# A two-stage convolution kernel on Trainium2: loads moved to ScalarE's queue, and two blocks made one

## The chip, the cores and the metric

The kernel runs on all 8 cores of one Trainium2 chip (trn2). Each core works on one image of the batch, with no exchange between cores. The metric is the device time of the slowest core in microseconds (us). Engines are named as in the profile: PE is TensorE's matmul, PEld its weight load, DVE is VectorE, ACT is ScalarE, POOL is GpSimd, SP is SyncE; "SPq" and "ACTq" are the instruction queues of SP and ACT, from which DMAs are issued.

## The reference

x has shape (8, 64, 256, 256), and C = 256 hidden channels lie between two 1x1 convolutions:

```python
x = conv(x, w_in)  + b_in              # 1x1, 64 -> 256 channels
xf = rfft2(x in 8x8 patches) * fft_filter[channel]
x = irfft2(xf)                         # a circular 8x8 convolution within each patch
x = depthwise_conv(x, w_dw, 7x7) + b_dw
x = gelu(x, exact)
x = conv(x, w_out) + b_out             # 1x1, 256 -> 64 channels
```

All in float32. The kernel multiplies in PE's reduced float32 form and keeps the accuracy by splitting operands in a high and a low part: hi*hi + hi*lo + lo*hi.

## The kernel before

The filter and the 7x7 taps of a channel are both linear and together reach from one 8x8 patch to a 14x14 area, so each channel has one "composite" matrix that takes the 64 pixels of a patch to the area. The kernel has three stages.

**Stage one** (`conv_in_beside_composites`, its own block, lines 170 to 396). PE alternates, in a list `steps` that is written out once and walked by all engines, between "sets" (the first 1x1 convolution for one column of patches of a 16-row strip; 16 strips of 16 sets, 256 sets) and "units" (the making of composites; 136 units). SP loads x, stores the hidden strips 0 to 14 to DRAM (`hidden`, L186, eight pieces for each strip, a strip's pieces during the next strip) and the composites (`composites`, L216). The last strip stays in SBUF (`h_last`). The last steps are the last unit and sets 254 and 255. Then SP waits until every store has landed (L218 to L221), and the block ends for all engines.

**Stage two** (`composites_applied_then_conv_out`, a second block from L496, up to L767). 64 groups of GRP = 4 channels. For each group k:

- SP loads the hidden values of the four channels, `load_h` (L515, 960 KB, 128 partitions, H_SLOTS = 3 buffers), and their composites, `load_e` (L510, 196 KB, 64 partitions, E_SLOTS = 3 buffers). A load of h waits until DVE is done with the buffer's last group (`h_lo`), a load of e until DVE has split its last group (`e_lo`).
- ACT casts the composites to their high part, four casts for each group (L662), two groups ahead: the casts of group k+2 lie between the four GELUs of group k. The GELU of a channel (L683) reads PSUM when PE has done the channel's pair (`mm_done`) and writes `g`, which has two buffers: at the first channel of group k ACT waits until all stores of group k-2 have landed (`g_stored`, `direct_put`).
- DVE makes, for each channel, the high part of h (L759), one of the four low parts of the next group's composites (L732) and the low part of h (L767). It may run four channels ahead of PE (V_SLOTS).
- PE does two channels at a time ("a pair", 72 matmuls in 64-row tiles, L600; two pairs for each group) when their low parts are there and PSUM is free: it has four channel buffers, so a pair needs the GELUs of the pair two before it.
- SP stores: `store_g` puts each channel's part for the start of stage three directly into SBUF (L523, four DMAs, one after each GELU), then five DMAs to DRAM (L528, 924 KB in all).
- POOL copies the last strip's part of each group into its h buffer (L711).

What sets the order is SP's one list:

```python
for k in range(GROUPS):
    if k + H_SLOTS - 1 < GROUPS:
        load_h(k + H_SLOTS - 1)      # group k+2
    if k + E_SLOTS < GROUPS:
        load_e(k + E_SLOTS)          # group k+3
    store_g(k)                       # waits for the group's four GELUs
```

So the loads of h for group k+2 and of e for group k+3 are issued when the five stores of group k-1 have been issued, and these wait for the GELUs of group k-1. Ahead of the loop SP issues h0, e0, b_in, b_dw, e1, h1, e2, w_out, b_out (L553 to L561). At the start of the block DVE zeroes PSUM borders, borders of `ehi` (L739 to L742) and of hi and lo, POOL borders of `elo` (L717 to L720); PE and ACT wait for all 14 (`zero`).

**Stage three** (same block, L635 to L703 and L769 to L780). The second 1x1 convolution in 128 steps, on GELU values from `direct` and from DRAM (`graw`).

Of the kernel before, what the change touches and what calls it, by code (L numbers as in the profile page):

```python
# [29 lines left out]
PATCH = 8  # L30
# [39 lines left out]
def conv_in_beside_composites(nc, sems, x, w_in_t, filt_t, wdw_t, cos_c, tap_c, e_dram, h_dram, h_last):  # L70
# [60 lines left out]
    with ExitStack() as ctx:  # L131
# [7 lines left out]
        stage = n_.sbuf("stage", [128, E_SLOTS, RUN])  # L139
        whi, wlo = n_.sbuf("w_hi", [128, C]), n_.sbuf("w_lo", [128, C])  # L140
        xs = n_.sbuf("xs", [128, 2, BLK_Y, HW])
        xsplit = n_.sbuf("xsplit", [128, 2, HALVES, SETS, PX])
        h_first = n_.sbuf("h_first", [128, C, BX])
# [16 lines left out]

        raw = h_last[:].rearrange("p c b -> p (c b)")
# [8 lines left out]
        block = ctx.enter_context(nc.Block())  # L170

        @block.sync
        def _(sp):
# [8 lines left out]
            def store(u, piece):  # L182
                for done in ev:
                    sp.wait_ge(done, (u + 1) * SETS // 2)
                c0, c1 = piece * C // PIECES, (piece + 1) * C // PIECES
                sp.dma_start(h_view[u, :, c0 // GRP:c1 // GRP, :],  # L186
                             hs[u % 2][:, c0:c1, :].rearrange("p (g j) b -> p g (j b)", j=GRP)
                             ).then_inc(h_stored[u % 2], DMA)
# [13 lines left out]
            for kind, a in steps:  # L202
                if kind == "set":
# [3 lines left out]
                    if u and m in STORE_AT:  # L207
                        store(u - 1, STORE_AT.index(m))
                else:
# [8 lines left out]
            for k in range(E_SLOTS):  # L218
                sp.wait_ge(e_stored[k], DMA * len(range(k, 2 * PARTS * PAIRS, E_SLOTS)))
            for k in range(2):  # L220
                sp.wait_ge(h_stored[k], DMA * PIECES * len(range(k, STRIPS - 1, 2)))  # L221

        @block.tensor
        def _(pe):
# [94 lines left out]
        @block.scalar  # L319
        def _(act):  # L320
# [24 lines left out]
        @block.gpsimd  # L345
        def _(pool):
            nc.gpsimd.memset(raw[:, int(cuts[3]):int(cuts[5])], 0.0).then_inc(raw_zero, 1)

        @block.vector
        def _(dve):  # L350
# [46 lines left out]


def composites_applied_then_conv_out(nc, sems, b_in_r, b_dw_r, e_dram, h_dram, h_last, w_out_t, b_out_c, g_dram, y):
# [52 lines left out]
    NB = 8  # L452
    with ExitStack() as ctx:
# [5 lines left out]
        direct = o.sbuf("direct", [128, KH, DIRECT, TY - 1, TX])  # L459
        mem = ExitStack()  # L460
        n = Stage(nc, sems, mem, "sp")
        b_in, b_dw = n.sbuf("b_in", [128, C]), n.sbuf("b_dw", [128, C])
        eraw = n.sbuf("eraw", [128, E_SLOTS, SPREAD, GRP, SPREAD])
        ehi = n.sbuf("ehi", [128, E_SLOTS, 2, GRP, E_ROWS, BLK_X])
        elo = n.sbuf("elo", [128, E_SLOTS, 2, GRP, E_ROWS, BLK_X])
        h = n.sbuf("h", [128, H_SLOTS, BY, GRP, BX])
        hi, lo = n.sbuf("hi", [128, V_SLOTS, BY, ROW]), n.sbuf("lo", [128, V_SLOTS, BY, ROW])
        g = n.sbuf("g", [128, 2, GRP, TY, TX])
        mem.close()
        ghi = o.sbuf("ghi", [128, HI_SLOTS, KH, TY - 1, BX])  # L470
        graw = o.sbuf("graw", [128, SLOTS, KH, LOAD, TY - 1, TX])

# [5 lines left out]
        zero = n.sem("zero")  # L478
# [17 lines left out]
        block = ctx.enter_context(nc.Block())  # L496
# [9 lines left out]
        @block.sync  # L506
        def _(sp):
            def load_e(k):
                wait(sp, e_lo, 4 * (k - E_SLOTS + 1))
                sp.dma_start(eraw[64:128, k % E_SLOTS].rearrange("p r c x -> p (r c x)"), e_dram[k]  # L510
                             ).then_inc(e_loaded[k % E_SLOTS], DMA)

            def load_h(k):
                wait(sp, h_lo, GRP * (k - H_SLOTS + 1))
                sp.dma_start(h[:, k % H_SLOTS, 0:STORED].rearrange("p y j b -> p (y j b)"),  # L515
                             h_dram[k].rearrange("p y j b -> p (y j b)")).then_inc(h_loaded[k % H_SLOTS], DMA)

            def store_g(k):
# [33 lines left out]

            load_h(0)  # L553
            load_e(0)
            for t, src in ((b_in, b_in_r), (b_dw, b_dw_r)):
                sp.dma_start(t[:], src.to_broadcast([128, C])).then_inc(b_loaded, DMA)
            load_e(1)
            load_h(1)
            load_e(2)
# [26 lines left out]
        @block.tensor  # L586
        def _(pe):
# [19 lines left out]
            pe.wait_ge(zero, 14)  # L607
# [48 lines left out]
        @block.scalar  # L656
        def _(act):
# [7 lines left out]
            AHEAD = E_SLOTS - 1  # L665

            act.wait_ge(zero, 14)
            for k in range(AHEAD):
                for part in range(4):
                    composite_hi(k, part % 2, 1 - part // 2)  # L670
            act.wait_ge(b_loaded, 2 * DMA)
            for c in range(C):
# [3 lines left out]
                if j == 0:  # L676

# [27 lines left out]
        @block.gpsimd  # L705
        def _(pool):
            def put_last(k):
# [3 lines left out]
                nc.gpsimd.tensor_copy(h[:, k % H_SLOTS, STORED], h_last[:, k * GRP:(k + 1) * GRP, :]).then_inc(h_put, 1)  # L711

            put_last(0)
            pool.wait_ge(h_put, 1)

            for t in (elo,):
                nc.gpsimd.memset(t[0:64, :, :, :, SPREAD:E_ROWS], 0.0).then_inc(zero, 1)  # L717
                nc.gpsimd.memset(t[64:128, :, :, :, 0:PATCH], 0.0).then_inc(zero, 1)
# [133 lines left out]
```

## Time and profile before

| what | us |
|---|---|
| median of 3 runs (lowest to highest) | 1398.76 (1388.18 to 1400.52) |
| the profiled execution, its own time | 1381.39 |
| its span, slowest core (core 5) | 1379.6 |
| spans of the 8 cores | 1363.3 to 1379.6 |
| PE busy (85% of the span) | 1167.4 |
| DVE busy (68%) | 931.3 |
| ACT busy (54%) | 738.2 |
| POOL busy (2%) | 23.0 |
| DMA moved 320.24 MB, mean | 232 GB/s |

The span runs from the first to the last instruction of the slowest core; the profiled execution's own time is 1.8 us more. The profile is one execution, and every duration below is of it. The granted clock of PE is given as a share of full speed: 1.00 is 2.4 GHz, 0.50 is 1.2 GHz. "DMA share" is the mean busy share of the core's 16 DMA engines.

### The profile page before, as it was taken

What the parts mean: (1) busy time and instruction counts of PE and PEld (TensorE: products, weight loads), DVE (VectorE), ACT (ScalarE), POOL (GpSimd) and SP (SyncE); (2) the same over time, 40 slices, a digit from 0 to 9 for tenths busy, and PEclk for the clock granted to TensorE, in tenths of its full rate; (3) what the DMA queues carried; (4) which work ended last, traced back from release to release, by engine and by line L of the source; (5) the groups of instructions that cost most, each with busy time, mean ns of one, the idle gap of its engine ahead of it and who ended that gap; (6) DMA issues with size and microseconds to landing.
All of it is one profiled execution on the core that took longest, in us unless ns stands there. A gap on an engine that the chain in (4) does not pass through costs nothing.

```text
span 1379.6 us, 31439 instructions; the slowest of 8 cores (1363.3 to 1379.6 us)
## 1 busy us (share of the span) xinstructions
PE 1167.4 (85%) x13072; PEld 1045.9 (76%) x13072; DVE 931.3 (68%) x1283; ACT 738.2 (54%) x1006; POOL 23.0 (2%) x73
## 2 busy tenths in 40 slices
PE   3988899899939899989988998989888978877776
PEld 3988898899939899889888998988888943333333
DVE  4757675667646666666666666655666659988887
ACT  2646555566524444454444444434445368877776
POOL 0000000000010000000000000000000000000000
PEclk9989999999969999999999999999999999999999
DMA  8499999999876878888778777786877679999994
GB/s 178 123 259 290 249 300 266 244 264 291 248 193 168 223 207 216 213 210 223 200 200 200 200 212 204 204 220 174 221 209 204 173 254 315 328 328 328 318 327 101
DMA packets 249332, 320.24 MB, mean 232 GB/s; under 512 B 15116, under 2 KB 195942, under 8 KB 242150
## 3 DMA queue, kind: packets, MB, share of 16 engines
q1 hardware_dynamic: 249190, 318.22, 84.0%
q8 instruction: 104, 1.70, 0.6%
q14 instruction: 38, 0.31, 0.1%
HBM read 156.42 MB, written 153.09 MB: 224 GB/s over the span
## 4 chain that ended last, share of the span: by engine, by line
DMA 25%; PE 14%; DVE 10%; SPq 8%; ACT 7%; issue 7%; ACTq 0%; POOL 0%; DVEq 0%
DMA sp_eraw<-composites 22%; PE out_ps L600 10%; SPq L528 6%; PE out_ps L643 4%; DVE h_last L780 3%; DVE out_graw L777 3%; ACT sp_g L683 3%; ACT sp_ehi L662 2%; ACT out_ghi L700 2%; DVE sp_lo L767 1%; DMA y<-h_last 1%; DVE sp_elo L732 1%; SPq L515 1%; SPq L523 1%; DVE out_direct L777 1%
## 5 line engine op out<-in xcount | busy, mean ns | idle before, releaser
L600 PE MATMUL out_ps<-sp_hi,sp_ehi 64*128 64x272 f32 (+9 forms) x3072 | 474.8, 302 | 90.1 <-DVE sp_lo L767 89.9
L600 PE MATMUL out_ps<-sp_lo,sp_ehi 64*128 64x272 f32 (+9 forms) x3072 | 469.6, 299 | 0.0
L600 PE MATMUL out_ps<-sp_hi,sp_elo 64*128 64x272 f32 (+9 forms) x3072 | 468.3, 298 | 0.0
L600 PEld LDWEIGHTS out_ps<-sp_hi,sp_ehi 64*128 64x128 f32 (+1 forms) x3072 | 308.0, 183 | 99.6 <-DVE sp_lo L767 75.8
L662 ACT CAST sp_ehi<-sp_eraw 64x448 fp32r<-64x448 f32 (+1 forms) x256 | 135.4, 530 | 345.6 <-DMA sp_eraw<-composites 341.0
L600 PEld LDWEIGHTS out_ps<-sp_hi,sp_elo 64*128 64x128 f32 (+1 forms) x3072 | 308.8, 184 | 0.0
L600 PEld LDWEIGHTS out_ps<-sp_lo,sp_ehi 64*128 64x128 f32 (+1 forms) x3072 | 308.8, 184 | 0.0
L759 DVE TENSOR_SCALAR sp_hi<-sp_h,sp_b_in 128x512 fp32r<-128x512 f32 x256 | 124.1, 485 | 162.1 <-DMA sp_h<-hidden 105.0
L643 PE MATMUL out_ps<-out_ghi,out_w_parts 128*64 128x512 f32 x512 | 167.1, 408 | 61.2 <-DVE out_graw L777 49.2
L683 ACT ACTIVATE sp_g<-out_ps,sp_b_dw 128x561 f32<-128x561 f32 x256 | 186.4, 730 | 58.4 <-PE out_ps L600 52.9
L732 DVE TENSOR_TENSOR sp_elo<-sp_eraw,sp_ehi 64x448 fp32r<-64x448 f32 (+1 forms) x256 | 144.1, 563 | 90.2 <-ACT sp_ehi L662 85.6
L767 DVE SCALAR_TENSOR_TENSOR sp_lo<-sp_h,sp_b_in,sp_hi 128x512 fp32r<-128x512 f32 x256 | 192.9, 754 | 8.3
L238 PE MATMUL in_psx<-in_w_hi,in_xsplit 128*128 128x256 f32 x512 | 143.3, 308 | 39.1 <-DVE in_xsplit L354 16.5
L643 PEld LDWEIGHTS out_ps<-out_ghi,out_w_parts 128*64 128x64 f32 x512 | 62.4, 137 | 139.8 <-DVE out_graw L777 92.0
L777 DVE TENSOR_TENSOR out_graw<-out_graw,out_ghi 128x1024 fp32r<-128x1024 f32 x112 | 136.3, 1227 | 25.2 <-ACT out_ghi L700 23.9
L238 PEld LDWEIGHTS in_psx<-in_w_hi,in_xsplit 128*128 128x128 f32 x512 | 102.0, 199 | 43.5 <-issue 26.2
L239 PE MATMUL in_psx<-in_w_lo,in_xsplit 128*128 128x256 f32 x512 | 134.2, 291 | 0.0
L700 ACT CAST out_ghi<-out_graw 128x1024 fp32r<-128x1024 f32 x112 | 112.9, 1057 | 0.7
L703 ACT ACTIVATE h_last<-out_ps,out_bias 64x512 f32<-64x512 f32 x64 | 82.3, 1285 | 53.4 <-PE out_ps L643 33.8
L239 PEld LDWEIGHTS in_psx<-in_w_lo,in_xsplit 128*128 128x128 f32 x512 | 102.4, 200 | 0.0
L265 PE MATMUL in_tp<-in_wdw_mov,in_tap_tab 128*128 128x192 f32 (+2 forms) x784 | 100.0, 281 | 0.2 <-DVE in_shifted L294 0.2
L265 PEld LDWEIGHTS in_tp<-in_wdw_mov,in_tap_tab 128*128 128x128 f32 x784 | 96.8, 200 | 0.6 <-issue 0.4
(55 smaller groups left out, 1093.1 us busy)
## 6 DMA issues: line engine op xcount, KB each, us to landing
sp_h<-hidden SPq DMA_DIRECT2D x64, 960.0 KB, 10.2
out_graw<-gelu SPq DMA_DIRECT2D x54, 1056.0 KB, 13.1
hidden<-in_h_first SPq DMA_DIRECT2D x64, 512.0 KB, 5.8
hidden<-h_last SPq DMA_DIRECT2D x56, 512.0 KB, 6.5
gelu<-sp_g SPq DMA_DIRECT2D x64, 363.0 KB
gelu<-sp_g SPq DMA_DIRECT2D x64, 330.0 KB
in_xs<-x SPq DMA_DIRECT2D x32, 512.0 KB, 8.6
y<-h_last SPq DMA_DIRECT2D x16, 1024.0 KB, 15.1
```

The lines of the kernel that those rows point to most:

```text
L238: pe.matmul(out, lhs, real(whi[:, :]), start=True, stop=False)
L239: mm = pe.matmul(out, lhs, real(wlo[:, :]), start=False, stop=True)
L265: mm = pe.matmul(tp[a % 2][:, at // BANK, at % BANK:at % BANK + wide], real(tap_tab[:, (X * 2 * ROWS + t) * 2 * PATCH:][:, 0:128]), real(w ...
L600: return pe.matmul(bank[0:rows * BLK_X, r0 + down - t0:r1 + down - t0, 0:cols], real(weights[:, at * BLK_X:(at + rows) * BLK_X]), real(v[p ...
L643: mm = pe.matmul(y_ps[0:D, q % NB].rearrange("p (t c) -> p t c", c=BX), real(w_parts[:, f, a]), real(v[:, f]), start=i == 0, stop=i == len ...
L662: act.copy(real(ehi[64 * half:64 * half + 64, k % E_SLOTS, d, :, PATCH * half:PATCH * half + SPREAD, 0:comp.shape[3]]), comp).then_inc(e_h ...
L683: act.activation(g[:, k % 2, j], ps[:, c % BUFS, AT[c % 2]:AT[c % 2] + TY * TROW].rearrange("p (t c) -> p t c", c=TROW)[:, :, 0:TX], ACT.G ...
L700: act.copy(real(ghi[:, q % HI_SLOTS]), window(q)).then_inc(g_hi, 1)
L732: dve.tensor_tensor(real(elo[64 * half:64 * half + 64, k % E_SLOTS, d, :, PATCH * half:PATCH * half + SPREAD, 0:cols]), comp, ehi[64:128, ...
L759: dve.tensor_scalar(real(big), src, in_bias, None, ALU.add).then_inc(h_hi, 1)
L767: dve.scalar_tensor_tensor(real(rest), src, in_bias, big, ALU.add, ALU.subtract).then_inc(h_lo, 1)
L777: dve.tensor_tensor(real(window(q)), window(q), ghi[:, q % HI_SLOTS], ALU.subtract).then_inc(g_lo, 1)
```

## The change

1. The loads of stage two go from SP's list to ACT's. At the first channel of group k, after that channel's cast, ACT issues `load_h(k+3)` and `load_e(k+4)` (and at k = 0 `load_e(3)` too), each with its buffer wait, ahead of the `g_stored` wait and the GELU. h2 is issued by ACT after the casts of group 0. SP keeps the first loads and all stores.
2. The two blocks become one: each engine runs its stage-one list and then its stage-two list. In place of the block's end stand waits on semaphores (`before`): `tables_used` (the last table unit is done), `all_done` (all matmuls, evictions and units of stage one) and `all_stored` (all its stores have landed).
3. SP issues stage two's first loads inside stage one, at set 254, after the last stores, with waits for the data they read and the buffers they overwrite; then it waits for `all_stored`. Their order is h0, e0, b_in, b_dw, e1, e2, h1. `w_out` and `b_out` follow.
4. The zeroing of `ehi` moves from DVE to POOL, which does it after `tables_used`, still in stage one.
5. The buffers get other places in SBUF, so that the early loads land where stage one no longer reads.

```diff
+                    if a == sets_total - 2:
+                        sp.wait_ge(x_hi, CUTS * STRIPS)
+                        sp.wait_ge(x_lo, CUTS * STRIPS)
+                        sp.wait_ge(mm_done, (STRIPS - 1) * SETS)
+                        for k in range(2):
+                            sp.wait_ge(h_stored[k], DMA * PIECES * len(range(k, STRIPS - 2, 2)))
+                        sp.wait_ge(piece_stored[0], DMA)
+                        for k in range(E_SLOTS):
+                            sp.wait_ge(e_stored[k], DMA * len(range(k, 2 * PAIRS, E_SLOTS)))
+                        first_loads(sp)
...
+        def load_e(eng, k):
+            wait(eng, e_lo, 4 * (k - E_SLOTS + 1))
+            eng.dma_start(eraw[64:128, k % E_SLOTS].rearrange("p r c x -> p (r c x)"), e_dram[k]
+                          ).then_inc(e_loaded[k % E_SLOTS], DMA)
+
+        def load_h(eng, k):
+            wait(eng, h_lo, GRP * (k - H_SLOTS + 1))
+            eng.dma_start(h[k % H_SLOTS][:, 0:STORED].rearrange("p y j b -> p (y j b)"),
+                          h_dram[k].rearrange("p y j b -> p (y j b)")).then_inc(h_loaded[k % H_SLOTS], DMA)
...
             for k in range(GROUPS):
-                if k + H_SLOTS - 1 < GROUPS:
-                    load_h(k + H_SLOTS - 1)
-                if k + E_SLOTS < GROUPS:
-                    load_e(k + E_SLOTS)
                 store_g(k)
...
+            all_done(pe)
+            pe.wait_ge(zero, 6)
+            pe.wait_ge(cleared, 8)
...
-            act.wait_ge(zero, 14)
+            tables_used(act)
             for k in range(AHEAD):
                 for part in range(4):
                     composite_hi(k, part % 2, 1 - part // 2)
+                if k == 0:
+                    all_done(act)
+                    all_stored(act)
+                    load_h(act, 2)
...
                 if j == 0:
+                    if k + H_SLOTS < GROUPS:
+                        load_h(act, k + H_SLOTS)
+                    if k == 0:
+                        load_e(act, E_SLOTS)
+                    if k + E_SLOTS + 1 < GROUPS:
+                        load_e(act, k + E_SLOTS + 1)
                     wait(act, g_stored[k % 2], G_DMAS * DMA * (k // 2))
...
+            tables_used(pool)
+            clear(ehi)
+            pool.wait_ge(cleared, 4)
+            all_done(pool)
             put_last(0)
             pool.wait_ge(h_put, 1)
+            clear(elo)
...
+        block = sems.enter_context(nc.Block())
+        @block.sync
+        def _(sp):
+            first[0](sp)
+            then[0](sp)
...
```

## Rows read from the trace of the kernel before

**Rows 1.** Busy time by stretch: PE, PEld, DVE, ACT, POOL, then clock, DMA share, GB/s.
```profile
389.00:405.50 16.50, 0.00 (x0) 0.00 (x0) 10.08 (x21) 3.90 (x9) 4.70 (x7) 0.50 0.84 206
405.50:1108.50 703.00, 636.30 (x9216) 626.72 (x9216) 441.20 (x760) 317.86 (x503) 17.60 (x61) 0.97 0.77 202
1108.50:1379.60 271.10, 201.48 (x768) 97.39 (x768) 227.06 (x192) 204.83 (x194) 0.00 (x0) 0.97 0.90 290
```
**Rows 2.** The chain that ended last, shares of the span by line.
```profile
DMA sp_eraw<-composites 22%; PE out_ps L600 10%; SPq L528 6%; PE out_ps L643 4%; DVE h_last L780 3%; DVE out_graw L777 3%; ACT sp_g L683 3%; ACT sp_ehi L662 2%; ACT out_ghi L700 2%; DVE sp_lo L767 1%; DMA y<-h_last 1%; DVE sp_elo L732 1%; SPq L515 1%; SPq L523 1%; DVE out_direct L777 1%
```
**Rows 3.** Waits between 405.5 and 1109: us in total, times, longest us.
```profile
ACT sp_ehi L662 <- DMA sp_eraw<-composites: 324.1, 61, 7.9
DVE sp_hi L759 <- DMA sp_h<-hidden: 105.0, 43, 5.1
PE out_ps L600 <- DVE sp_lo L767: 89.9, 46, 23.5
```
**Rows 4.** Timeline of SP's queue, stores and load of one group.
```profile
699.09 4.54 SPq L528 DMA_DIRECT2D gelu<-sp_g  x5
...
704.16 0.78 SPq L510 DMA_DIRECT2D sp_eraw<-composites  x1
```
**Rows 5.** Timeline of ACT, the same stretch; idle time before it in brackets.
```profile
709.73 0.73 ACT L683 ACTIVATE sp_g<-out_ps,sp_b_dw 128x561 f32<-128x561 f32 x1
717.10 0.57 ACT L662 CAST sp_ehi<-sp_eraw 64x448 fp32r<-64x448 f32 x1 [6.64 <-DMA sp_eraw<-composites]
```
**Rows 6.** Timeline of ACT at the start of stage two, four pairs.
```profile
412.54 0.73 ACT L683 ACTIVATE sp_g<-out_ps,sp_b_dw 128x561 f32<-128x561 f32 x1 [5.24 <-PE out_ps L600]
...
426.73 0.73 ACT L683 ACTIVATE sp_g<-out_ps,sp_b_dw 128x561 f32<-128x561 f32 x1 [2.17 <-PE out_ps L600]
```
**Rows 7.** Busy time by stretch, two neighbours in stage two.
```profile
930.00:935.00 5.00, 1.64 (x14) 1.64 (x16) 4.35 (x8) 4.60 (x8) 0.00 (x0) 0.75 0.72 218
935.00:940.00 5.00, 5.00 (x52) 5.00 (x50) 2.11 (x4) 0.58 (x1) 0.29 (x1) 0.56 0.50 137
```
**Rows 8.** Lines L515 and L510: issue ns min/median/max; under each, its landing.
```profile
L515 SPq DMA_DIRECT2D sp_h<-hidden x64: 319/452/2081, 389.0 to 1085.5; - x64
...
DMA to landing us min/median/max: 7.3/10.2/13.1
...
L510 SPq DMA_DIRECT2D sp_eraw<-composites x64: 457/840/2091, 389.3 to 1074.9; - x64
...
DMA to landing us min/median/max: 6.6/10.5/12.9
```
**Rows 9.** Timeline of DVE, two channels, first and last of six.
```profile
417.25 0.49 DVE L759 TENSOR_SCALAR sp_hi<-sp_h,sp_b_in 128x512 fp32r<-128x512 f32 x1 [0.95 <-PE out_ps L600]
...
420.89 0.75 DVE L767 SCALAR_TENSOR_TENSOR sp_lo<-sp_h,sp_b_in,sp_hi 128x512 fp32r<-128x512 f32 x1
```
**Rows 10.** Timeline of SP's queue at the seam of the stages.
```profile
383.49 1.24 SPq L186 DMA_DIRECT2D hidden<-in_h_first  x1
388.97 0.32 SPq L515 DMA_DIRECT2D sp_h<-hidden  x1
```
**Rows 11.** Busy time by stretch, at the seam.
```profile
388.00:391.00 3.00, 0.00 (x0) 0.00 (x0) 1.56 (x3) 0.00 (x0) 1.95 (x2) 0.50 0.03 3
```
**Rows 12.** The chain in order of time, at the seam.
```profile
390.47 9.14 DMA sp_b_dw<-b_dw_r
```
**Rows 13.** Timeline of PE, the first pair of stage two.
```profile
405.58 0.59 PE L600 MATMUL out_ps<-sp_hi,sp_ehi 64*128 64x272 f32 x2 [23.46 <-DVE sp_lo L767]
```
**Rows 14.** Busy time by stretch, within one group of stage two.
```profile
719.00:722.00 3.00, 2.23 (x34) 2.03 (x33) 2.57 (x6) 2.90 (x5) 0.00 (x0) 1.00 0.93 331
722.00:726.00 4.00, 4.00 (x66) 4.00 (x64) 2.64 (x5) 0.33 (x1) 0.29 (x1) 1.00 0.70 97
```
**Rows 15.** Waits of SP's queue: the last group's stores, after the last issue.
```profile
SPq L572 <- DMA gelu<-sp_g: 2.8, 1, 2.8
```
**Rows 16.** Line L528: issue ns min/median/max.
```profile
L528 SPq DMA_DIRECT2D gelu<-sp_g x320: 308/488/2746, 419.8 to 1114.1; - x160
```

More of the change, by code:

```diff
@@ L159, in conv_in_beside_composites, with all_stored, tables_used, all_done @@
         h_stored = [n_.sem(f"h_stored{i}") for i in range(2)]
+        piece_stored = [n_.sem(f"piece_stored{i}") for i in range(PIECES)]
+        def all_stored(eng):
+            for k in range(E_SLOTS):
+                eng.wait_ge(e_stored[k], DMA * len(range(k, 2 * PARTS * PAIRS, E_SLOTS)))
+            for done in piece_stored:
+                eng.wait_ge(done, DMA)
+        def tables_used(eng):
+            eng.wait_ge(unit_done, 1 + max(n for n, unit in enumerate(units) if unit[0] == "table"))
+        def all_done(eng):
+            eng.wait_ge(mm_done, sets_total)
+            eng.wait_ge(unit_done, len(units))
+            for done in ev:
+                eng.wait_ge(done, sets_total // 2)
+            eng.wait_ge(by_act, act_before[-1])
+            eng.wait_ge(by_dve, dve_before[-1])
         raw = h_last[:].rearrange("p c b -> p (c b)")
@@ L217, in _, with on_tensor @@
                                      ).then_inc(e_stored[k % E_SLOTS], DMA)
[L218 to L224, printed above, removed]
+            all_stored(sp)
+        def on_tensor(pe):
             pe.wait_ge(w_split, 2)
@@ L317, in circ_of, with on_scalar @@
             return tile[:, :, t * PER_UNIT:(t + 1) * PER_UNIT]
-        @block.scalar
-        def _(act):
+        def on_scalar(act):
             def split_hi(u, cut):
@@ L504, in window, with first_loads, on_sync @@
             return graw[:, i % SLOTS, :, l, :, c0:c0 + BX]
[L506 to L516, printed above, removed]
+        def load_e(eng, k):
[6 more added lines that the diff above has]
+                          h_dram[k].rearrange("p y j b -> p (y j b)")).then_inc(h_loaded[k % H_SLOTS], DMA)
+        def first_loads(sp):
+            load_h(sp, 0)
+            load_e(sp, 0)
+            for t, src in ((b_in, b_in_r), (b_dw, b_dw_r)):
+                sp.dma_start(t[:], src.to_broadcast([128, C])).then_inc(b_loaded, DMA)
+            load_e(sp, 1)
+            load_e(sp, 2)
+            load_h(sp, 1)
+        def on_sync(sp):
             def store_g(k):
@@ L665, in _ @@
             AHEAD = E_SLOTS - 1
-            act.wait_ge(zero, 14)
+            all_stored, tables_used, all_done = before
+            tables_used(act)
             for k in range(AHEAD):
@@ L793, in program, with _ @@
         h_last = sems.enter_context(nc.sbuf_tensor("h_last", [128, C, BX], F32))
-        conv_in_beside_composites(nc, sems, x, w_in_t, filt_t, wdw_t, cos_c, tap_c, e_dram, h_dram, h_last)
-        composites_applied_then_conv_out(nc, sems, b_in_r, b_dw_r, e_dram, h_dram, h_last, w_out_t, b_out_c, g_dram, y)
+        before = []
+        then, first_loads = composites_applied_then_conv_out(nc, sems, before, b_in_r, b_dw_r, e_dram, h_dram, h_last,
+                                                             w_out_t, b_out_c, g_dram, y)
+        first, events = conv_in_beside_composites(nc, sems, first_loads, x, w_in_t, filt_t, wdw_t, cos_c, tap_c, e_dram, h_dram, h_last)
+        before += events
+        block = sems.enter_context(nc.Block())
[3 more added lines that the diff above has]
+            then[0](sp)
+        @block.tensor
+        def _(pe):
+            first[1](pe)
+            then[1](pe)
+        @block.scalar
+        def _(act):
+            first[2](act)
+            then[2](act)
+        @block.gpsimd
+        def _(pool):
+            first[3](pool)
+            then[3](pool)
+        @block.vector
+        def _(dve):
+            first[4](dve)
+            then[4](dve)
 def shape_constants():
```

87 lines of the change are left out of this document (39 added, 48 removed).

## The prediction

> **What bounds the kernel now.** I read the busy time by stretch first [rows 1]. Stage two takes 703.0 us of the 1379.6 us span, stage three 271.1 us, and between them and stage one lies a seam in which PE does nothing. Within stage two PE is busy 636.3 us at a mean clock of 0.97, so 66.7 us are idle. DVE is busy 441 us and ACT 318 us; neither is a bound by its sum.
>
> Who makes PE idle? The chain that ended last [rows 2] has one item that stands out: the DMA of the composites with 22% of the span, about 300 us, and SP's store issues with 6% beside it. The waits of this stage agree [rows 3]: ACT waits 324 us in 61 pieces for composites, DVE 105 us for h, PE 90 us for DVE (23.5 of these at the seam). ACT's idle time costs nothing by itself, but the cast that waits stands in ACT's list ahead of four GELUs, and these GELUs free PSUM for PE and `g` for SP.
>
> The loop can be followed in one group. SP begins the five stores of a group at 699.09 and needs 4.54 us; the h load takes half a microsecond, and the e load is issued at 704.16 [rows 4]. ACT's cast that needs it begins at 717.10, after 6.64 us of idle [rows 5]: 12.9 us from issue to cast. Then ACT runs through four casts and four GELUs, 4 x (0.57 + 0.73) = 5.2 us by these rows, and the next stores begin. One turn carries two groups, as the load in it is for three groups ahead and the cast is made two ahead. The average turn is 2 x 703.0/64 = 22.0 us: 11.0 us for each group.
>
> What would PE need? In the first groups everything had been loaded, and the GELUs that wait for PE start at 412.54 and, three pairs later, at 426.73 [rows 6]: 4.73 us for a pair, 9.46 us for a group. All 128 pairs at that pace are 605.4 us; the first pair took 6.96 us from PE's start at 405.58 [rows 13], 2.2 us more. So an undisturbed stage is 607.6 us where the trace has 1108.5 - 405.6 = 702.9 us: 95.3 us more. Of these 66.7 are idle; the rest, 28.6, fits the clock: PE idles for 3.4 us in one 5 us stretch, the granted clock falls to 0.75 and then 0.56, that is to 1.2 GHz for most of the next stretch, and that one starts 52 matmuls in its 5 us [rows 7] where the stage's mean, 9216 in 636.3 us of busy time, would give 72. If the stalls go, the slow stretches behind them should go too.
>
> **The change part by part.**
>
> *Loads one group earlier and out of SP's list.* The e load of group k+4 is now issued at ACT's first channel of group k, no longer behind five stores. Take T as the time at which PE ends the second pair of group k-1. ACT does two GELUs and a cast (2.0 us), one more cast (2.5 us), and then waits for DVE to finish channel 4k+3. DVE may start 4k+2 at T and needs for two channels 417.25 to 421.64, 4.4 us [rows 9]. Then the two issues: at SP's medians 0.45 + 0.84 = 1.3 us [rows 8]. So h(k+3) is on its way at T+4.9 and e(k+4) at T+5.7. The cast of group k+4 stands in group k+2, at about T + 2 x 9.46 + 2.0 = T+20.9: 15 us of lead against a longest landing of 12.9 us. h(k+3) is needed when DVE gets to channel 4(k+3), 2.5 groups after T, T+23.6: 18.7 us against 13.1. Both loads are hidden, and both waits of rows 3 go.
>
> *Two issues and a wait on ACT.* Queued behind them is the GELU of channel 4k. Without them it would run when PE ends its pair at T+4.73; with them it runs at T+5.7. For that PE does not wait at once: it has the next pair's PSUM. The path goes over the second cast of the group, at T+7.0, and DVE's low part of composites and of h for channel 4k+5 (0.50 + 0.75 us): T+8.3, while PE wants it at T+9.46. Slack 1.2 us, so an issue pair of up to 2.5 us costs nothing; beyond it every microsecond is one for each group. No ACT issue stands in the trace. The bounds by SP's rows are 0.78 us (both minima) and 4.2 us (both maxima, about 2.1 us each [rows 8]); the lower can't gain anything, as PE is not waiting for it. I take 1.3, the medians of the same transfers. The cover is DVE's and PE's own time; without it the 1.3 us would be 83 us over 64 groups.
>
> *SP without loads.* Stores no longer stand behind buffer waits. Per group SP has four direct issues and 4.5 us of stores, under 7 us of 9.46. Late next: the stores themselves, first rival.
>
> *The seam.* SP's last store is issued at 383.49 and takes 1.24 us; the first load goes at 388.97 [rows 10]. The new place for it is about 384.9, 4.1 us earlier, and the DMA engines, which stood still from 388 to 391 [rows 11], get work at once. Behind it nothing changes in kind: b_dw lands 9.1 us after its issue [rows 12], until 399.6; DVE's first low parts take 6.0 us from there, and PE starts at 405.6 [rows 13]. In the new order the loads follow stores still in flight, so not all of 4.1 us need arrive. Ends 0 and 4.1; I take 3.5, nearer to the hole's 3 us and the issue's 4.1.
>
> *Edits at nothing.* `ehi` is zeroed by POOL, which sits idle in stage one; DVE, relieved of it, waited for b_dw until 399.6 anyway. POOL's `elo` memsets are done long before PE's start. The single block's waits are for things that PE and ACT had to have. The h2 load waits for `all_stored` on ACT, with the casts of group 1 behind it; the stores have landed by 388, before any composite is there. The memory moves cost nothing I can see, and stage three keeps its 271 us.
>
> *What the Trainium skill says against this.* "DMA: Bandwidth & Descriptors", under "Issuing engines are not separate DMA queues": DMAs started by different engines run on the same 16 DMA engines and interleave; a second issuer saves only the time of issuing. Taken alone the rule would leave the transfers' pace as it is and make the second rival below, at 1395 us. The same page, under "Queues, rings and completion order", has each DMA engine go round between the queue rows at packet boundaries, which is what would make the stores later (first rival).
>
> **The sum.** Stage two loses 95.3 us if nothing is late. I leave one sixth of it, 16 us, for single late transfers and a clock that falls behind some of them: 79.3. That is 9.71 us for a group. With the seam 82.8 us: 1381.4 - 82.8 = 1298.6 us in terms of the profiled execution. The median of the runs stands 1.26% above that execution (1398.76 to 1381.39), so the forecast is 1315 us. Its own range goes from a full gain, 1381.4 - 95.3 - 4.1 = 1282, times 1.0126 = 1298, to 9.9 us for a group, 1331.
>
> **Rivals.**
>
> *The stores take the place of the loads.* ACT's GELU of group k+1 needs the stores of group k-1 landed. Hidden so far: the cast ahead of that GELU waits for an e load issued behind those same stores. New loop of two groups: 0.6 us, 4.54 us of issues, the landing L, four GELUs and three casts among them in about 5 us: 10.1 + L. Against 18.9 us, PE's two groups, it decides from L = 8.8 us. For it: loads now run beside the stores from a second queue. Against it: the last group's stores, with no load beside them, landed 2.8 us after the last issue [rows 15]. With L = 10.5, the median of e at the end of a whole burst [rows 8], a group takes 10.3 us: 64 x 10.3 + 2.2 = 661, a gain of 41.5 + 3.5, 1336, as a median 1353 us. Chance 0.26.
>
> *The transfers were the bound.* Stage two moves 202 GB/s at a share of 0.77 [rows 1]. At 9.46 us for a group it would need 235 GB/s, at that efficiency a share of 0.90. For it: within a group there are 4 us with a share of 0.70 and only 97 GB/s, so packets get slow for some reason. Against it: the 3 us before them had 331 GB/s at 0.93 [rows 14], stage three 290 at 0.90 [rows 1]. If the pace can't rise, the group stays at 11.0 us and only the seam is won: 1378, as a median 1395 us. Here too the change would have done what it says and moved no time. Chance 0.10.
>
> *Slower: ACT's issues are long.* SP's issues reach 2.75 us at the longest when stores crowd the descriptor path [rows 16], and ACT's two issues fall at T+4.4, within SP's own store burst (T+2.6 to T+7.1). At 2.5 us each, 5.0 for the pair, 2.5 us beyond the slack, a group takes 12.0 us: 64 x 11.96 + 2.2 = 768 against 702.9, with the seam +61: 1443, as a median 1461 us. It makes the kernel slower by over 1% from 4.3 us for the pair, just beyond both maxima of the load lines; against it, the medians are 1.3. Chance 0.09.
>
> **How the numbers follow.** Forecast 0.55, stores 0.26, transfers 0.10, slow issues 0.09. The forecast and the stores rival both mean faster by over 1% (about what a measurement of this kernel tells from no change): 0.81; the transfers rival lies within 1%: 0.10; slower 0.09. The range takes in the forecast's low end with a little for the runs' own spread, 1290, and goes up through the stores rival to 10.6 us for a group (702.9 - 680.6 + 3.5 = 25.8 less: 1355.6, as a median 1373), 1375. Left out are the last two rivals, 0.19.
>
> **What would show it.** Right: ACT's wait for composites falls from 324 to a few tens of us; PE is idle under 15 us between its first and its last matmul of stage two and the clock there is 0.99 or more; the waits that remain on ACT's GELU are for PE, spaced 4.7 us by pairs; DMA in the stage rises to about 230 GB/s; PE starts some 3.5 us sooner after stage one. The first rival would show as GELUs at a group's first channel that wait for the DMA of `gelu`; the second as loads that land later than 15 us with 202 GB/s unchanged; the third as ACT issues of over 2 us and PE waiting for DVE at the third channel of a group. The prediction is wrong if stage two takes more than 640 us, or if stage three or stage one moves by more than 5 us.

## The result, and the profile after

The changed kernel takes 1335.93 us (median of 4, 1328.55 to 1338.09) where the kernel before, in the same runs, takes 1395.33: a ratio of 0.957, interval 0.951 to 0.963. It is faster by 4.3%, within the range, but 21 us above the forecast, and not in the way that the likeliest case had it. Medians and ratios, here and below, leave out the slower executions in which the cores of one die ran at a lower granted clock.

Busy time by stretch of the changed kernel, as in [rows 1]: the seam, stage two, stage three, on the slowest core.

```profile
389.00:411.70 22.70, 0.00 (x0) 0.00 (x0) 6.61 (x17) 4.40 (x9) 4.72 (x7) 0.53 0.87 236
411.70:1060.50 648.80, 621.90 (x9216) 615.32 (x9216) 442.80 (x760) 317.52 (x502) 17.91 (x61) 0.98 0.77 219
1060.50:1336.30 275.80, 204.74 (x768) 98.34 (x768) 226.16 (x192) 204.77 (x194) 0.00 (x0) 0.96 0.90 285
```

Stage two fell from 703.0 to 648.8 us; PE is busy 621.9 us of it and still idle 26.9 where it was idle 66.7. Its clock is 0.98 instead of 0.97, and the DMA engines move 219 GB/s instead of 202 at the same share of 0.77. The rows above are of one core, so I also took the stages on all eight cores of each profiled execution, from the start of PE's first matmul of stage two to the start of its last:

| mean of 8 cores, us | before | after |
|---|---|---|
| stage one, to PE's last matmul in it | 381.9 | 383.9 |
| seam, from there to PE's first matmul of stage two | 23.8 | 22.9 |
| stage two | 696.6 | 644.0 |
| stage three | 270.8 | 275.2 |

Stage two gave 52.6 us, the seam 0.9.

The waits of ACT in stage two say what took the place of the old one [rows 3]:

```profile
ACT sp_g L721 <- DMA gelu<-sp_g: 202.5, 42, 7.0
ACT sp_g L721 <- DVE sp_elo L775: 55.9, 14, 5.1
ACT sp_g L721 <- PE out_ps L625: 45.1, 37, 3.9
```

The wait for composites, 324 us before, is no longer among them (over the whole span it is 16.1 us, two waits, 12.7 of it the first load). In its place the GELUs wait 202.5 us for the stores of `g` to land, in 42 of 64 groups. That is the first rival. The chain that ended last has changed accordingly: its first item is the DMA of `gelu`, with 19% of the span, where it was that of the composites [rows 2].

One turn of the new loop, first in SP's queue, then ACT with its queue, then the chain in order of time:

```profile
818.24 4.56 SPq L565 DMA_DIRECT2D gelu<-sp_g  x5
```
```profile
820.11 0.33 ACTq L542 DMA_DIRECT2D sp_h<-hidden  x1
820.47 1.48 ACTq L537 DMA_DIRECT2D sp_eraw<-composites  x1
...
832.54 0.73 ACT L721 ACTIVATE sp_g<-out_ps,sp_b_dw 128x561 f32<-128x561 f32 x1 [4.51 <-DMA gelu<-sp_g]
```
```profile
821.80 10.71 DMA gelu<-sp_g
```

The stores of one group are issued from 818.24 to 822.80. In the middle of that, at 820.11 and 820.47, ACT issues the loads of h and e, 1156 KB beside the 924 KB of the stores. The stores have landed at 832.5, 9.7 us after the end of their issues, and the GELU that needs the buffer had waited 4.5 us by then. In the prediction's formula, 10.1 + L for two groups, L = 9.7 gives 9.9 us for a group; the stage has (644.0 - 2.2)/64 = 10.03. From here on L is this time, from the end of a group's last store issue to the landing of its stores. Over groups 6 to 60 of all eight cores its median, read from the updates of the stores' semaphore in the trace, is 10.2 us here and 4.1 us in the kernel before. So the formula and its limit of 8.8 us agree with the trace; what I had wrong is L.

### The profile page after: what moved, and what is told of

It reads as the page before. It is cut to its first block, busy times and chain, and to the rows that moved or that the text cites. A ratio compares the mean times of both kernels' runs of the same rounds, so it can differ in the third digit from the quotient of the medians.

```text
span 1336.3 us, 31452 instructions; the slowest of 8 cores (1320.6 to 1336.3 us)
## 1 busy us (share of the span) xinstructions
PE 1159.9 (87%) x13072; PEld 1039.2 (78%) x13072; DVE 928.8 (70%) x1279; ACT 738.3 (55%) x1006; POOL 27.3 (2%) x77
## 4 chain that ended last, share of the span: by engine, by line
DMA 32%; PE 31%; DVE 12%; SPq 9%; issue 8%; ACT 7%; ACTq 0%; DVEq 0%
DMA gelu<-sp_g 19%; PE out_ps L625 13%; SPq L565 6%; DMA y<-h_last 5%; PE in_tp L291 5%; DMA hidden<-in_h_first 3%; PE out_ps L671 3%; DVE h_last L821 3%; PE in_psx L264 3%; DVE out_graw L818 3%; ACT sp_g L721 3%; PE in_psx L265 2%; ACT sp_ehi L689 2%; ACT out_ghi L738 1%; PE in_tp L284 1%
## 5 line engine op out<-in xcount | busy, mean ns | idle before, releaser
L625 PE MATMUL out_ps<-sp_hi,sp_ehi 64*128 64x272 f32 (+8 forms) x3072 | 468.8, 299 | 50.7 <-DVE sp_lo L808 50.1
L625 PE MATMUL out_ps<-sp_lo,sp_ehi 64*128 64x272 f32 (+9 forms) x3072 | 464.1, 295 | 0.0
L625 PE MATMUL out_ps<-sp_hi,sp_elo 64*128 64x272 f32 (+9 forms) x3072 | 463.0, 295 | 0.0
L721 ACT ACTIVATE sp_g<-out_ps,sp_b_dw 128x561 f32<-128x561 f32 x256 | 186.5, 730 | 320.3 <-DMA gelu<-sp_g 202.5
L625 PEld LDWEIGHTS out_ps<-sp_hi,sp_ehi 64*128 64x128 f32 (+1 forms) x3072 | 302.0, 180 | 57.3 <-DVE sp_lo L808 33.1
L625 PEld LDWEIGHTS out_ps<-sp_hi,sp_elo 64*128 64x128 f32 (+1 forms) x3072 | 303.1, 180 | 0.0
L625 PEld LDWEIGHTS out_ps<-sp_lo,sp_ehi 64*128 64x128 f32 (+1 forms) x3072 | 303.0, 180 | 0.0
L689 ACT CAST sp_ehi<-sp_eraw 64x448 fp32r<-64x448 f32 (+1 forms) x256 | 135.5, 531 | 22.3 <-DMA sp_eraw<-composites 16.1
L808 DVE SCALAR_TENSOR_TENSOR sp_lo<-sp_h,sp_b_in,sp_hi 128x512 fp32r<-128x512 f32 x172 | 129.6, 753 | 5.6
L800 DVE TENSOR_SCALAR sp_hi<-sp_h,sp_b_in 128x512 fp32r<-128x512 f32 x172 | 83.4, 485 | 57.6 <-PE out_ps L625 32.8
## 6 DMA issues: line engine op xcount, KB each, us to landing
sp_h<-hidden ACTq DMA_DIRECT2D x41, 960.0 KB, 10.7
```

The source lines that it names most:

```text
L625: return pe.matmul(bank[0:rows * BLK_X, r0 + down - t0:r1 + down - t0, 0:cols], real(weights[:, at * BLK_X:(at + rows) * BLK_X]), real(v[p ...
L689: act.copy(real(ehi[64 * half:64 * half + 64, k % E_SLOTS, d, :, PATCH * half:PATCH * half + SPREAD, 0:comp.shape[3]]), comp).then_inc(e_h ...
L721: act.activation(g[:, k % 2, j], ps[:, c % BUFS, AT[c % 2]:AT[c % 2] + TY * TROW].rearrange("p (t c) -> p t c", c=TROW)[:, :, 0:TX], ACT.G ...
L800: dve.tensor_scalar(real(big), src, in_bias, None, ALU.add).then_inc(h_hi, 1)
L808: dve.scalar_tensor_tensor(real(rest), src, in_bias, big, ALU.add, ALU.subtract).then_inc(h_lo, 1)
```

## The experiments

The stage times below are means of the eight cores as above. The rows come from four sittings, each with its own runs of the kernel before (medians 1386.3 to 1395.5); the ratio is to these.

| kernel | loads of h and e are issued | stage two | time, median | ratio to before (interval) |
|---|---|---|---|---|
| before | SP, behind the stores | 696.6 | | |
| changed | ACT, new distance, within the store burst | 644.0 | 1335.9 | 0.957 (0.951 to 0.963) |
| e1_loads_only | as changed | 640.8 | 1335.0 | 0.963 (0.959 to 0.967) |
| e2_seam_only | as before | 695.0 | 1383.4 | 0.999 (0.996 to 1.002) |
| e3_third_g | as changed, three g buffers | 611.0 | 1315.4 | 0.948 (0.943 to 0.954) |
| e4_direct12 | as changed | 624.5 | 1323.3 | 0.954 (0.951 to 0.958) |
| e5_small_h | as changed, a third of h | 613.4 | 1298.3 (one) | |
| e6_sp_early | SP, new distance, ahead of the stores | 609.5 | 1298.0 | 0.935 (0.927 to 0.942) |
| e7_act_late | ACT, old distance | 609.5 | 1296.7 | 0.930 (0.926 to 0.934) |
| e8_b_first | as changed | 641.5 | 1333.4 | 0.955 (0.950 to 0.960) |
| f1_third_channel | as changed, at the third channel | 648.8 | 1335.3 | 0.963 (0.960 to 0.966) |
| f2_direct_half | as changed, half of the direct bytes | 615.5 | 1299.1 | 0.937 (0.935 to 0.939) |
| e9_split | as changed, six stores | 629.5 | 1318.4 | 0.954 (0.945 to 0.962) |
| f3_act_late_marked | as e7 | 611.0 | 1293.4 (one) | |

**Which part gained: e1_loads_only and e2_seam_only.** In the first, the loads alone move, with two blocks as before:

```diff
 # kernel before, ACT, at j == 0
+                    if k + H_SLOTS < GROUPS:
+                        load_h(act, k + H_SLOTS)
+                    if k == 0:
+                        load_e(act, E_SLOTS)
+                    if k + E_SLOTS + 1 < GROUPS:
+                        load_e(act, k + E_SLOTS + 1)
```

> The kernel before with two blocks, its seam and its buffers as they were; only the loads of stage two from h2 and e3 on are issued by ACT, h for three groups ahead and e for four. Theory A (the loads' place is the whole gain, and the stores' landing is what is left): stage two falls from 697 us (mean of the eight cores) to about 644 as in the changed kernel, the time is within 5 us of the changed kernel's 1336, ratio to before 0.955 to 0.965, and ACT waits some 200 us for the DMA of gelu. Theory B (the single block and the early first loads carry a good part): the time lies 10 us or more above 1336.

In the second, the changed kernel gets SP's old list back, and ACT issues no loads:

```diff
 # changed kernel, SP
+            before[2](sp)
             for k in range(GROUPS):
+                if k + H_SLOTS - 1 < GROUPS:
+                    load_h(sp, k + H_SLOTS - 1)
+                if k + E_SLOTS < GROUPS:
+                    load_e(sp, k + E_SLOTS)
                 store_g(k)
```

> The changed kernel with one block and early first loads, but the loads of the groups from h2 and e3 on are back in SP's list, at their old distance. Theory A: stage two is as before (about 697 us as the mean of the cores), ACT waits over 300 us for composites, and only the seam's 0 to 4 us are gained: ratio 0.995 to 1.00. Theory B: 10 us or more below the kernel before.

Theory A in both. The loads alone give 1335.0 us, the changed kernel's time (the intervals of the two ratios overlap), with 215 us of waiting for `gelu`; the seam alone gives a ratio of 0.999, whose interval includes 1. The single block, the early first loads and the zeroing on POOL are together worth nothing that can be measured.

**Is the stores' landing the limit: e3_third_g.** A third buffer of `g` lets the GELUs wait for stores that are three groups old:

```diff
-    DIRECT = 16
+    DIRECT = 12
...
-        g = n.sbuf("g", [128, 2, GRP, TY, TX])
+        g = (g_two[:, 0], g_two[:, 1], g_third[:])
...
-                    wait(act, g_stored[k % 2], G_DMAS * DMA * (k // 2))
+                    wait(act, g_stored[k % 3], G_DMAS * DMA * (k // 3))
```

> The changed kernel with a third buffer of g, so that the GELUs of group k wait for the stores of group k-3; to make room, 12 instead of 16 steps of stage three get their values directly. Theory A (the stores' landing closes a loop over two groups): with a loop over three groups 10.1 us + L of 10 to 13 us fit in 28.4 us, the wait for gelu (202 us on ACT) falls under 20 us, stage two takes 608 to 622 us instead of 644 (mean of the cores), the time is 22 to 36 us below the changed kernel if four direct steps fewer cost nothing. Rival (the transfers themselves can't go faster than 221 GB/s): stage two stays at 640 or more, and the wait moves to composites or h, whose loads then land later than 15 us after their issue.

Stage two takes 611.0 us at a clock of 1.00 on the mean: the 607.6 us that the prediction worked out for an undisturbed stage, within 3.4. The transfers go at 231 GB/s, so they were not the bound: the second rival falls. One number missed: on the slowest core ACT still waits 113 us for `gelu` in 28 groups, and PE is left alone all the same. The time won against e1, of the same sitting and with the changed kernel's loop, is 20 us; it is less than the 30 of the stage, as stage three takes 280 us with 12 direct steps.

Its control missed:

> The changed kernel with 12 instead of 16 direct steps and nothing else: the control for the third buffer. Both theories: stage two as in the changed kernel within 4 us, stage three longer by 0 to 6 us, as four more steps read their values from DRAM.

With 12 direct steps alone stage two fell to 624.5 us. So part of what e3 won may not be the third buffer's; this led to two more experiments at the end.

**What makes the stores late: e5_small_h.**

```diff
+            rows = STORED if k < H_SLOTS else STORED // 3
```

> The changed kernel, but from group 3 on the h loads bring 5 of the 15 stored strips (320 KB instead of 960), so the rows of the other strips are left from an earlier group. It tells what makes the stores land 10.3 to 12.7 us after their last issue. Theory A (the bytes of the loads beside the stores make them late): a third less to move in a group, the stores land 3 to 6 us sooner, the wait for gelu falls under 40 us and stage two takes 608 to 622 us. Rival (the stores are late by their own form, whatever runs beside them): the wait for gelu stays over 120 us and stage two over 635.

613.4 us, ACT waits 7.0 us for `gelu` in two groups, and the median of L is 5.5 us: with fewer bytes to load, the stores are not late. Whether it is the bytes as such or the moment at which they come, e5 can't tell; the next experiments can. ACT's wait for DVE's release of the load buffers, a new one of the change, is still there and even grew, from 56 to 140 us for `sp_elo`, while PE is busy 611.5 of 613.7 us (mean of the cores). So a GELU that stands behind a load on ACT is not what costs time.

**Queue or distance: e6_sp_early and e7_act_late.** The change did two things to the loads, another queue and a greater distance. One experiment keeps the distance and goes back to SP's queue, the other keeps ACT's queue and goes back to the old distance:

```diff
 # e6: SP, store_g(k), after the group's first direct store
+                    if j == 0:
+                        if k + H_SLOTS < GROUPS:
+                            load_h(sp, k + H_SLOTS)
+                        if k == 0:
+                            load_e(sp, E_SLOTS)
+                        if k + E_SLOTS + 1 < GROUPS:
+                            load_e(sp, k + E_SLOTS + 1)
 # e7: ACT, at j == 0
-                    if k + H_SLOTS < GROUPS:
-                        load_h(act, k + H_SLOTS)
-                    if k == 0:
-                        load_e(act, E_SLOTS)
-                    if k + E_SLOTS + 1 < GROUPS:
-                        load_e(act, k + E_SLOTS + 1)
+                    if k > 0 and k + H_SLOTS - 1 < GROUPS:
+                        load_h(act, k + H_SLOTS - 1)
+                    if k + E_SLOTS < GROUPS:
+                        load_e(act, k + E_SLOTS)
```

> The changed kernel with its loads back in SP's queue, but at the new distance: h three and e four groups ahead, issued after the first direct store of group k and so ahead of group k's five stores. Theory A (the distance is what counts, not the queue): the loads stay hidden and the time is within 8 us of the changed kernel's 1336; in one queue the loads go ahead of the stores, so these may land sooner by some us and the time may fall to 1315. Rival (the second queue counts, as the loads then needn't stand behind stores): composites are late again, ACT waits over 150 us for them, and the time is over 1360.

> The changed kernel with the loads in ACT's queue, but at the old distance: at the first channel of group k ACT issues h for group k+2 and e for group k+3. Theory A (the distance counts): e has 9 us from its issue to its cast, with landings of 11 us ACT waits some 2 to 4 us in each group for composites, stage two takes 660 to 700 us, the time 1350 to 1390. Rival (getting out of SP's list behind the stores is enough): the time is within 8 us of the changed kernel's 1336.

For e7 both theories were wrong: it is 39 us faster than the changed kernel. e6 is at 1298, 38 us faster, below what either of its theories had allowed. In both, stage two is an undisturbed one, here of e7:

```profile
411.90:1021.70 609.80, 609.74 (x9216) 609.27 (x9216) 444.97 (x760) 316.47 (x501) 17.95 (x61) 1.00 0.82 232
```
```profile
ACT sp_g L719 <- PE out_ps L625: 279.6, 126, 7.8
ACT sp_g L719 <- DMA gelu<-sp_g: 2.2, 1, 2.2
```

PE is busy 609.74 of 609.80 us, and ACT waits for PE in 126 of 128 pairs. So neither the second queue nor the greater distance is needed; either alone is enough, and both together are worse. e6 has the greater distance and is not slowed, so the distance as such is not the cause. What the two have in common is the moment of the loads. In e6 they are issued between two bursts of stores (median of L 4.6 us); in e7 some 2.4 us before a burst (4.8 us), as their buffers were released a group earlier and nothing holds them until T+4.4. In the changed kernel they come 1.9 us after a burst has begun.

**The moment itself: f1_third_channel and f3_act_late_marked.**

```diff
 # f1: changed kernel, ACT: the loads alone, moved (the waits for the stores stay at j == 0)
-                if j == 0:
+                if j == 2:
```

> The changed kernel with its loads at the new distance (h three, e four groups ahead) in ACT's queue, but issued at the third channel of a group instead of the first, where DVE has long released the buffers. Theory C (at the first channel the loads wait for DVE until T+4.4 and so are issued in the middle of SP's store burst, T+2.6 to T+7.1; stores and loads then go through the DMA engines at the same time and the stores land late): at T+9.5 the stores have landed, the loads get the other half of the period, the wait for gelu falls under 20 us and stage two takes 608 to 615 us, as with the loads in SP's queue and with the old distance. Rival D (it is the greater distance as such, more buffers in flight at once): stage two stays at 635 to 650 us.

f1 missed theory C's number: 648.8 us. Its trace shows that the loads did not go where they were meant to, and that they still put theory C to the test. SP's queue, then ACT's:

```profile
790.06 3.66 SPq L565 DMA_DIRECT2D gelu<-sp_g  x5
...
800.88 4.04 SPq L565 DMA_DIRECT2D gelu<-sp_g  x5
```
```profile
795.90 0.33 ACTq L542 DMA_DIRECT2D sp_h<-hidden  x1
...
803.44 0.73 ACT L722 ACTIVATE sp_g<-out_ps,sp_b_dw 128x561 f32<-128x561 f32 x1 [2.54 <-PE out_ps L625]
803.66 0.33 ACTq L542 DMA_DIRECT2D sp_h_third<-hidden  x1
804.03 1.67 ACTq L537 DMA_DIRECT2D sp_eraw<-composites  x1
804.20 0.48 ACT L689 CAST sp_ehi<-sp_eraw 64x336 fp32r<-64x336 f32 x1
...
816.63 0.73 ACT L722 ACTIVATE sp_g<-out_ps,sp_b_dw 128x561 f32<-128x561 f32 x1 [5.97 <-DMA gelu<-sp_g]
```

In the program these loads stand after the group's second GELU and third cast. In the trace they are issued 0.2 us after the group's first GELU has begun, ahead of three instructions that stand before them. So those at 803.66 fall 2.8 us after the burst has begun, within the stores' issue (800.88 to 804.92), and these stores are late: the GELU at 816.63, which needs them, has waited 5.97 us. The loads of the turn before, at 795.90, come 2.2 us after the end of their burst (790.06 to 793.72), and these stores are in time: the GELU at 803.44, which needs them, waited for PE alone. Both kinds occur throughout f1. Of its groups 6 to 60 on the eight cores, 219 have the h load issued within the burst, with a median of L of 10.5 us (8.9 to 11.7 for the middle 80%); 213 have it behind the burst, with 4.8 us (3.8 to 6.4). The queue, the distance and the bytes are the same in both. So theory C's cause holds, and rival D falls; what missed is the place that I had given the loads. As a turn of the loop carries two groups, about one late landing in each turn leaves the stage as long as the changed kernel's.

The landing of stores that nobody waits for is also shown by the other kernel, which marks it with a small POOL instruction:

```diff
 # f3: e7, POOL
             for k in range(1, GROUPS):
+                if k >= 4:
+                    pool.wait_ge(g_stored[k % 2], G_DMAS * DMA * ((k - 4) // 2 + 1))
+                    nc.gpsimd.memset(mark[:, k:k + 1], 0.0)
                 put_last(k)
```

> The kernel with loads in ACT's queue at the old distance, with one addition: after a group's stores have landed POOL, which has little to do, zeroes an unused column, so that the landing of stores that nobody waits for stands in the trace. Stage two stays at 610 us. Theory C (loads ahead of the store burst, not within it): from the last store's issue to the landing 4 to 8.8 us, under the 8.8 us from which the stores close the loop. Against C: 9 us or more.

SP's queue, ACT's queue, and POOL's mark:

```profile
801.72 4.34 SPq L565 DMA_DIRECT2D gelu<-sp_g  x5
...
811.44 4.65 SPq L565 DMA_DIRECT2D gelu<-sp_g  x5
```
```profile
808.93 0.33 ACTq L542 DMA_DIRECT2D sp_h_third<-hidden  x1
...
818.43 0.33 ACTq L542 DMA_DIRECT2D sp_h<-hidden  x1
```
```profile
810.46 0.10 POOL L767 MEMSET sp_mark<- 128x1 f32 x1 [8.43 <-DMA gelu<-sp_g]
...
820.36 0.10 POOL L767 MEMSET sp_mark<- 128x1 f32 x1 [9.53 <-DMA gelu<-sp_g]
```

The issues end at 806.06 and 816.09, the stores have landed at 810.46 and 820.36: L = 4.4 and 4.3 us, at the low end of theory C's 4 to 8.8 (the median over the cores is 5.0). The loads are issued at 808.93, 2.5 us before the burst that begins at 811.44, and again at 818.43. Stores of the same bytes land in 4.3 us here, where the stage moves 232 GB/s, and in 9.7 in the changed kernel, where it moves 219, by the moment at which the loads are issued. Why loads within the burst hold up the stores so long is not shown.

**The rest: f2_direct_half, e9_split, e8_b_first.** The first two follow the control that missed.

```diff
 # f2: eight of the sixteen rows of each direct store
-                    sp.dma_start(direct[c:c + 1, f]...
+                    sp.dma_start(direct[c:c + 1, f, 0:DIRECT // 2]...
 # e9: the store of 88 partitions as one of 80 and one of 8
-                (0, slice(FIRST_PX + DIRECT, PX), slice(FIRST_PX + DIRECT, PX), 0),
+                (0, slice(FIRST_PX + DIRECT, PX - 8), slice(FIRST_PX + DIRECT, PX - 8), 0),
+                (0, slice(PX - 8, PX), slice(PX - 8, PX), 0),
```

> The changed kernel, but each direct store brings 8 of its 16 rows (16.5 KB instead of 33), the other rows staying zero; the stores to DRAM are as they were. It is for the 20 us that the control with 12 direct steps won in stage two. Theory E (the direct stores, into one partition each, hold up what stands behind them): stage two falls to 610 to 628 us. Rival F (it was the form of the stores to DRAM, 92 and 12 partitions instead of 88 and 8): stage two stays at 638 to 650.

> The changed kernel with the store of 88 partitions cut in two, of 80 and of 8, so six stores to DRAM for each group instead of five. Theory F (the form of the large store makes the stores late): stage two falls to 610 to 632 us. Rival E (its form doesn't matter): stage two stays within 6 us of 644, longer if the sixth issue of 0.5 us counts.

Both are faster, 615.5 and 629.5 us, so neither answer excludes the other. In a loop at its limit this needs little: 28.5 us of the stage are 0.45 us for a group, or 0.9 us in a turn of two groups. The traces tell where the time went (medians over the cores). With half of the direct bytes L is 8.2 us instead of 10.2, and the five issues take 4.1 us as before. In the control L is still 10.3, but its issues take 3.2 us; in e9 they are 3.8 and 10.0. So what the control won came with shorter issues and not with earlier landings. The moment of the loads is thus not the only thing that sets this loop: the direct stores lengthen L (f2), and by the formula the time to issue the stores counts as much as L. Why 12 direct steps make the issues shorter was not tested.

```diff
 # e8: first_loads
-            load_h(sp, 0)
-            load_e(sp, 0)
             for t, src in ((b_in, b_in_r), (b_dw, b_dw_r)):
                 sp.dma_start(t[:], src.to_broadcast([128, C])).then_inc(b_loaded, DMA)
+            load_e(sp, 0)
+            load_h(sp, 0)
```

> The changed kernel with b_in and b_dw as the first of the early loads, then e0, h0, e1, e2, h1. The idle time of PE at the seam is 22.7 us as the mean of the cores of the changed kernel, and its chain ends with b_dw's landing 11.7 us after its issue. Theory A (b_dw is the last of what DVE needs because it stands behind h0 and e0): the seam gets 2 to 5 us shorter. Rival (all first loads share the DMA engines, so another of them is last): the seam stays within 1.5 us. The whole time moves by less than its interval either way, so the seam is read from the traces of the eight cores.

The seam got longer, 25.8 us instead of 22.9: neither expectation. In its chain h0, now behind b_in, b_dw and e0, has become the last to land:

```profile
392.95 11.93 DMA sp_h<-hidden
```

So giving b_dw the first place makes another load the last, as the rival had it, though at 2.9 us more.

## Why the prediction was right, and where it was not

By the prediction's own sign it is wrong: stage two takes 648.8 us on the slowest core, 644.0 as the mean, where 640 was the limit. PE's idle time (26.9 us, not under 15), the clock (0.98, not 0.99), the rate (219 GB/s, not 230) and the waits on the GELU say the same. That the range holds the result comes from the first rival, through which it had been widened. And that the median is only 21 us above the forecast is in part luck: the sum promised 82.8 us for the profiled execution, which lost 43.3 (1381.39 to 1338.09). The forecast then added 1.26%, 16 us, because the median had stood so far above the profiled execution before; in the changed kernel it stands 2 us below it.

- **What bounds the kernel.** Right. The loop over the composites' DMA was the bound, and PE's need of 607.6 us for an undisturbed stage is what four kernels reach (609.5 to 611.0). The clock that falls behind stalls came back with them: 1.00 in all four.
- **Loads one group earlier are hidden.** Right in its effect, the wait for composites is gone. But the greater distance was not what hid them: e7 has the old one and no such wait. It was enough not to stand behind five stores.
- **Two issues and a wait on ACT.** The pair takes 0.33 + 1.48 = 1.8 us by the medians of the changed kernel (the second up to 2.78), under the 2.5 that cost nothing. e5, with ACT's longer wait and PE without a stall, agrees that they cost PE nothing. The slow-issue rival did not occur.
- **SP without loads, "the stores themselves" next.** This is the step that failed. The sum charged nothing for the stores' landing beyond the 16 us left for single late transfers: it took the stores as hidden, with L under 8.8 us. I held L to be small because stores with no load beside them land in 2.8 us [rows 15]. Yet my own times had the loads at T+4.9 and T+5.7, inside the burst from T+2.6 to T+7.1; I used these times in the third rival and not for L. Measured, L has a median of 10.2 us, ACT waits 202.5 us for `gelu`, and the gain of stage two is 52.6 us (mean of the cores) instead of 79.3. The first rival, given 0.26, came true. Its L of 10.5, the landing of another transfer, is near the measured one; its stage of 661 us is 12 above the slowest core's 648.8. Its 1336 us for the profiled execution met 1338.09 because stage three and what lies ahead of stage two were 5 and 6 us longer on that core; its median of 1353 has the 1.26% in it.
- **The seam.** The term was mis-sized: 3.5 us forecast, 0.9 measured as the mean of eight cores, 21 to 25 us on single ones. As means of the cores the first load is issued 3.8 us sooner after PE's last matmul, but b_dw only 2.5, and b_dw takes 10.7 us to land instead of 9.0; on the slowest core 11.7 instead of 9.1 [rows 12]. That the last stores of stage one beside it are the reason is likely but not shown:

```profile
393.89 11.72 DMA sp_b_dw<-b_dw_r
```

- **Edits at nothing.** Nothing in the runs speaks against it. Stage three of the changed kernel is 4.4 us longer on the mean, but 270.8 and 271.3 us in f1 and e9, which have the same places in SBUF, so the places don't explain it.
- **The second rival** (transfers as the bound) fell with e3, e6 and e7: 231 to 233 GB/s.
- **Who issues the loads.** With every load in SP's queue (e6) the stage takes 609.5 us, as long as with ACT's queue in e7. What was worth 34 us here is when the transfers meet, not who issues them. "DMA: Bandwidth & Descriptors" of the Trainium skill, "Issuing engines are not separate DMA queues", says that a second issuer saves only issue time; these two runs agree.

## What to carry to other kernels

A wait that covers another is not free of charge: ahead of removing it, work out the loop that it hides, with the landing time under the new overlap, and not the landing time of a transfer that runs alone. When loads and stores share the DMA engines, the moment of the issue counts more than its queue: here loads issued between two store bursts, from either queue, left PE without a stall, and the same loads within the burst cost 34 us. A greater prefetch distance whose buffer is released just then can put the load at the worst moment; try the smaller distance as well.

## What the hardware showed that I had not expected

- A DMA in ACT's list is issued ahead of engine work that stands before it: in f1 0.2 us after a GELU began, while two casts and a GELU that stand ahead of the DMA in the list had still to run (803.44, 803.66 and 804.20 above). "Advanced Engine Details and Errata" of the Trainium skill, "Sequencer Loop", has the sequencer push engine instructions into a queue and go on; the trace agrees. So a DMA's place in the list is not its place in time: in f1 it followed the last wait ahead of it that was not yet met, that of the group's first GELU.
- Stores of 924 KB landed 2.8 us, 4.3 us or 9.7 us after their last issue: alone, with the loads ahead, and with the loads in their midst. With the loads right behind them, in the kernel before, it was 4.1 us by the median.
- The issue of the same e load took 0.84 us on SP (median) [rows 8], 1.48 us on ACT within SP's store burst, and 0.46 us on ACT ahead of the burst (e7); that of h 0.45 us on SP and 0.33 on ACT in the changed kernel.
